# All eight adapter numbers are read in one go, ahead of the first weight transfer

## The edit

`EARLY` becomes `B` (8), so the one read ahead of the loop fetches all eight adapter numbers, and the second read after the eighth chunk is gone. Nothing else differs: the order of the transfers, their waits, and the range assertion ahead of each sample's first use are as before.

```diff
-    EARLY = 4
+    EARLY = B
...
             adapters = list(read_adapters(0, EARLY))
             for n in range(len(stream)):
...
                 if n >= STAGES:
                     wait_consumed(stream[n - STAGES])
                 load_chunk(n, adapter if kind == "w0" else None)
-                if n == STAGES - 1:
-                    adapters += read_adapters(EARLY, B)
```

## The program it belongs to

```python
def _L0_cond_ref(x, adapter_ids, weight):
    w = weight[adapter_ids]                       # (8, 512, 512) out of (16, 512, 512)
    return jnp.einsum('bsi,boi->bso', x, w)
...
x = x + _L0_ffn_ref(_L0_cond_ref(x, itok_B_0_15, L0_cond_weight), L0_ffn_weight, L0_ffn_weight_scale_inv, L0_ffn_bias)
x = x + _L1_ffn_ref(_L1_cond_ref(x, L1_cond_weight, L1_cond_bias, L1_cond_lora_A, L1_cond_lora_B, itok_B_0_4), L1_ffn_W_org, L1_ffn_lora_down, L1_ffn_lora_up, L1_ffn_lora_keys, L1_ffn_Wq)
```

## Where the time went without the edit

| | before |
|---|---|
| median of 3 runs | 149.1 us (149.07 to 149.42) |
| profiled execution, its own time | 149.45 us |
| span of the profiled execution | 147.8 us |
| granted TensorE clock, mean | 1.000 |
| PE busy | 142.7 us (97%) |
| DVE busy | 114.4 us (77%) |
| ACT busy | 76.4 us (52%) |
| DMA moved | 23.23 MB, mean 157 GB/s |

### One profiled run, no edit

One profiled execution on the slowest core, in us unless ns is written; L12 is line 12 of the kernel. 1 busy time (PEld: TensorE's weight loads), 2 busy tenths in 40 slices (PEclk: granted clock), 3 DMA queues, 4 the chain that ended last, 5 costly groups with the idle time before them and its releaser, 6 DMA issues.

```text
span 147.8 us, 2146 instructions
## 1 busy us (share of the span) xinstructions
PE 142.7 (97%) x734; PEld 118.5 (80%) x734; DVE 114.4 (77%) x164; ACT 76.4 (52%) x118; POOL 26.0 (18%) x40
## 2 busy tenths in 40 slices
PE   5899999999999999999999999999999999999992
PEld 2299999889888888788888788877888888888882
DVE  1001699879998794499999966979999999699753
ACT  2001469597697963654577856329596445800000
POOL 2000001116224000000000000004984259000000
DMA  2799999999986500000000000000999999962145
GB/s 74 243 340 420 408 408 402 396 401 403 325 339 184 218 1 4 0 0 0 0 0 0 4 0 0 0 0 0 129 132 134 144 160 177 184 151 78 62 151 213
DMA packets 12507, 23.23 MB, mean 157 GB/s; under 512 B 1616, under 2 KB 5968, under 8 KB 12496
## 3 DMA queue, kind: packets, MB, share of 16 engines
q1 hardware_dynamic: 6048, 17.57, 31.9%
q0 software_dynamic: 5872, 5.25, 23.8%
q10 hardware_dynamic: 576, 0.27, 0.7%
HBM read 16.79 MB, written 2.10 MB: 128 GB/s over the span
## 4 chain that ended last, share of the span: by engine, by line
PE 87%; DMA 6%; SPq 4%; issue 1%; DVE 0%
PE bank L1110 27%; PE bank L1112 26%; PE bank L1111 26%; DMA staged<-w 6%; PE bank L1217 3%; SPq L358 2%; PE bank L1158 2%; PE bank L1142 1%; PE bank L1231 1%; SPq L363 1%; PE bank L1314 1%; SPq L353 0%; PE bank L1327 0%; SPq L371 0%; DVE staged L957 0%
## 5 line engine op out<-in xcount | busy, mean ns | idle before, releaser
L413 POOL DMA_DIRECT2D staged<-x x8 | 10.4, 1583 | 55.2 <-ACT staged L553 55.0
L707 DVE TENSOR_TENSOR y_lo<-bank,y_hi 128x512 fp32r<-128x512 f32 x8 | 5.5, 687 | 17.2 <-ACT y_hi L466 17.2
L1110 PE MATMUL bank<-y_hi,wd_hi 128*128 128x256 f32 (+1 forms) x52 | 17.2, 330 | 0.0
L1111 PE MATMUL bank<-y_lo,wd_hi 128*128 128x256 f32 (+1 forms) x52 | 16.8, 324 | 0.0
L1112 PE MATMUL bank<-y_hi,wd_lo 128*128 128x256 f32 (+1 forms) x52 | 16.8, 324 | 0.0
L1142 PEld LDWEIGHTS bank<-x,staged 128*128 128x128 f32 x96 | 10.9, 192 | 2.6 <-issue 2.6
L1110 PE MATMUL bank<-x1s_hi,w_hi 128*128 128x512 f32 x32 | 12.6, 394 | 0.0
L1112 PE MATMUL bank<-x1s_hi,w_lo 128*128 128x512 f32 x32 | 12.5, 391 | 0.0
L1111 PE MATMUL bank<-x1s_lo,w_hi 128*128 128x512 f32 x32 | 12.5, 390 | 0.0
L1142 PE MATMUL bank<-x,staged 128*128 128x128 f32 x96 | 11.4, 277 | 0.8 <-DMA staged<-w 0.7
L553 ACT ACTIVATE staged<-bank 128x512 f32<-128x512 f32 x16 | 9.2, 591 | 4.9 <-PE bank L1112 4.9
(11 more groups left out here) (166 smaller groups left out, 380.7 us busy)
## 6 DMA issues: line engine op xcount, KB each, us to landing
staged<-w SPq DMA_DIRECT2D x18, 512.0 KB, 9.2
staged<-x POOLq DMA_DIRECT2D x8, 256.0 KB, 8.1
staged<-staged POOLq DMA_DIRECT2D x8, 256.0 KB, 5.3
x<-xT SPq DMA_DIRECT2D x7, 256.0 KB, 7.1
out<-staged SPq DMA_DIRECT2D x7, 256.0 KB, 2.0
staged<-wd SPq DMA_DIRECT2D x2, 512.0 KB, 9.6
staged<-worg SPq DMA_DIRECT2D x2, 512.0 KB, 9.0
staged<-down SPq DMA_DIRECT2D x2, 512.0 KB, 8.7
```

Of the source, the lines that this page charges most:

```text
L413: pool.dma_start(by_batch(total[h][m]), half_x1(h, m), accum_op=ALU.add).then_inc(added[h][m], 16)
L707: return nc.vector.tensor_tensor(out_lo, value, f32(hi), ALU.subtract)
L1110: nc.tensor.matmul(acc, s_hi, m_hi, start=first, stop=False, skip_group_check=on_top)
L1111: nc.tensor.matmul(acc, s_hi, m_lo, start=False, stop=False, skip_group_check=on_top)
```

## On the chip

Slower: a run takes 1.1% more time than it did.

| | before | after |
|---|---|---|
| median of 6 runs | 149.08 us | 151.05 us (150.46 to 152.75) |
| ratio of the two kernels | | 1.0108, 95% interval 1.0076 to 1.0141 |
| span of the profiled execution | 147.8 us | 149.7 us |
| granted TensorE clock, mean | 1.000 | 0.988 |
| PE busy | 142.7 us | 143.6 us |

The kernel became slower by 1.1%, about 1.6 us (0.0108 x 149.08 us). The ratio leaves out disturbed executions, of which there was one of each kernel.

A forecast was written before the change was run, and what follows sets the result against it. The prediction took TensorE to bound the kernel. It summed 149.1 + 0.45 for four more numbers in the front read - 0.05 = 149.5 us, range 148.8 to 150.1 us.

The forecast's parts named there:

- That TensorE bounds the kernel, and that only the head counts: Whole kernel: TensorE busy all 40.00 us from 60 to 100 us; a head change counts through the first weight matmul, 7.53 us.
- That taking the second read away is worth next to nothing: After the eighth chunk: fourth sample's transfers issued some 5 us earlier but queued; TensorE wins at most 0.17 us.
- The 0.05 us that the sum took off: Term of the sum, subtracted from 149.1 + 0.45 us; the prediction doesn't say what it stands for.
- The way to the other side: Stream, 8 to 12 us: if SyncE's pause caused 347 GB/s, 0.7 us comes back, giving 148.5 us; faster had 0.10.
- What four more numbers cost: Front read, ahead of the first weight issue: about 112 ns a number, 0.45 us for four more.
- the dear case: Front read: a number costs all of 851 / 4 = 213 ns, giving 149.95 us.
- That the delay goes through one to one: From the first weight issue: nothing covers the 0.45 us; the whole stream and the 17.07 us landing shift with it.
- The 0.43 given to slower: Whole kernel: chance 0.43 of slower, beside 0.47 for within 0.3% and 0.10 for faster.

## Afterwards

### Why the prediction was wrong

The main cause of the measured outcome is the longer read of SyncE ahead of the first weight transfer. The numbers are loaded in 1881 ns instead of 851 ns, the first transfer is issued at 4.25 us instead of 3.12 us, and the last weight chunk of the first three samples releases TensorE 1.4 us later at full clock (18.64 us in the changed kernel with one more matmul on zeros, against 17.21 us); nothing behind makes up for it, as TensorE is busy almost without a break from there on. Reading four in front and leaving the second read out (the upper samples took the lower samples' weights) gave 149.2 us against 149.31 us; reading eight in front and putting the second read back gave 151.08 us.

- **That TensorE bounds the kernel, and that only the head counts: right.** In the changed kernel the products of the first three samples ended 1.90 us later, and the span was 1.9 us longer.
- **That taking the second read away is worth next to nothing: right.** With it taken away alone, the kernel took 0.999 (0.9971 to 1.0008) of the time before, though the fourth input was issued 5.0 us earlier. The DMA engines had a queue of eight chunks and were at a share of 1.04 from 12 to 16 us, so the early issue only waited in it. The 0.05 us that the sum took off for this had no source, and no run shows it. The way to the other side, that SyncE's pause made the 347 GB/s from 8 to 12 us and that it would come back as a gain, fell with the same run: without the pause the windows from 8 to 10 and from 10 to 12 us moved 311 and 380 GB/s, and with it 313 and 380. Its 148.5 us also left out the 0.45 us of the longer read; with it, 149.1 + 0.45 - 0.7 is about 148.9 us.
- **What four more numbers cost: this step failed.** I put a number at (851 - 515) / 3 = 112 ns, so 0.45 us for four more, from one label on another engine, and 213 ns as the dear case. Measured: 1.03 us. No fixed price per number fits the front reads of these runs: four took 851 ns, five 1972 ns, six 2370 ns and eight 1881 to 2087 ns. Among them it is a step above four. The line through a load of one and a load of four had both its points on the near side of the step. Why there is a step is open, and the count alone doesn't explain every load: behind queued transfers two and three numbers took 2800 and 3687 ns, and four took 1338 ns. The Trainium skill, page "Runtime: NRT & Kernel Launch", section "Instruction fetch mechanics", gives some 200 ns per register for a TENSOR_LOAD; four (213 ns each) agree with it and eight (235 to 261 ns each) come near it, five (394 ns each) and six (395 ns each) don't.
- **That the delay goes through one to one: right for the first matmul, short by about 0.25 us for the rest.** The prediction let the whole stream shift by what the read cost. The issue moved by 1.13 us and the first matmul by 1.01 us. The last weight chunk of the first three samples moved by 1.43 and 1.47 us in the two profiles at full clock, with one and two more matmuls on zeros, in which the issue itself was 1.17 and 1.22 us late. In those the transfers from 10 to 12 us moved 258 and 269 GB/s instead of 380. The early issue of the fourth sample's transfers isn't the cause: with eight numbers in front and the second read put back the same window moved 254 GB/s. Why the dip gets deeper when the stream starts later isn't known.

```profile
10.00:12.00 2.00, 1.90 (x18) 1.74 (x17) 0.00 (x0) 0.60 (x1) 0.00 (x0) 1.00 0.98 380
10.00:12.00 2.00, 2.00 (x20) 2.00 (x20) 0.00 (x0) 0.00 (x0) 0.00 (x0) 1.00 0.88 258
10.00:12.00 2.00, 2.00 (x11) 2.00 (x11) 0.00 (x0) 0.00 (x0) 0.00 (x0) 0.50 0.91 254
```

These are that window in the kernel before, with one more matmul on zeros, and with the second read put back (us, busy of PE, PEld, DVE, ACT, POOL, then PEclk, DMA share, GB/s).

- **What the prediction didn't have: TensorE's clock.** With 1.86 us of waiting ahead of the first weights the granted clock fell to 0.51, the 1.2 GHz level, from 9.5 to 13.0 us in the profiled execution. The ten executions of the two kernels with eight numbers and three matmuls on zeros (the changed one and the one with the second read put back) fall in two halves: the five at a mean clock of 1.000 took 150.46 to 150.84 us, four at 0.987 to 0.989 took 151.32 to 151.43 us, about 0.75 us more, and one at 0.977 took 152.75 us. With one or two more matmuls on zeros, so that the wait was 1.28 us or nothing, the mean clock of all ten executions was 0.998 or more. The added matmuls also give TensorE more work ahead of the wait, and no run parts the two. But with five numbers in front the clock stayed at 1.00 behind a wait of 1.44 us at the head and fell to 0.50 right behind one of 4.8 us further on, which speaks for the wait. The Trainium skill, page "TensorE: Matmul & The Clock Gate", section "Part 1: The HAM clock gate (the "warmup" mystery)", says that the lower clock is the default and activity lifts it; the low level after an idle stretch agrees, though here it began about 1 us after the work had started again.

The sum as it should have been: 149.1 + 1.2 for the issue + 0.25 for the stream = 150.55 us, and about 0.75 us more where the clock falls, 151.3 us; measured 150.46 to 150.69 us and 151.41 to 151.43 us. My range ended at 150.1 us, as even its dear case took the read for linear. The 0.43 given to slower was too little for the direction.

### What to carry to other kernels

A scalar read that stands ahead of the first transfer is on the path in full when the first compute already waits for that transfer, as here. One that stands behind enough queued transfers can be free: here it held up SyncE for 5.0 us, nearly three times as long as the 1.7 us of the front read, and leaving it out gained nothing. So read in front only what the first transfers need, and let a read of five be measured before it is taken for a read of four and a bit. A longer wait at the head can cost twice, the wait itself and then the clock; a look at the granted clock in windows behind the wait tells whether it did.

### What was not expected of the hardware

- A register load of four numbers in front took 851 ns and one of five to eight 1881 to 2370 ns, six being the longest. Five and six have one profile each, four has two and eight four. Why it steps wasn't looked into, and neither was whether the count decides or where in the array the block begins and ends.
- The same read behind queued transfers is dearer in its pointer: 2540 to 3518 ns in four profiles, against 846 to 963 ns at the start. Its numbers are dearer too: four took 1228 and 1338 ns against 851 ns, three 3687 ns and two 2800 ns. With five or six numbers in front the next transfer was issued only at 16.20 or 16.08 us, against 13.80 us in the kernel before.
- The matmuls on zeros run at half speed while the granted clock reads 1.00. TensorE's weight loads in the kernel with one more matmul on zeros show the passes 0.85 us apart and then 0.43 us, and the window around them, below, reads 1.00 (PEclk). So a mean clock of 1.000 says nothing of these first microseconds.

```profile
4.32 0.34 PEld L1336 LDWEIGHTS bank<-y_tok 128*128 128x128 f32 x1 [0.52 <-issue]
5.18 0.34 PEld L1336 LDWEIGHTS bank<-y_tok 128*128 128x128 f32 x1 [0.52 <-issue]
5.79 0.19 PEld L1337 LDWEIGHTS bank<-y_tok 128*128 128x128 f32 x1 [0.28 <-issue]
6.22 0.19 PEld L1337 LDWEIGHTS bank<-y_tok 128*128 128x128 f32 x1 [0.24 <-issue]
```

```profile
4.00:8.00 4.00, 3.24 (x6) 1.05 (x4) 0.00 (x0) 0.03 (x1) 0.00 (x0) 1.00 0.59 180
```
